# A vision tower's expert stage: pair sums of two heads per VectorE operation, and a negation folded into the log-sum

### What does this kernel compute?

```python
sim = jnp.einsum('btphn,hkpn->pbthk', q, keys)      # two sets of 64 key similarities for each of 4 heads
sc, ix = jax.lax.top_k(sim, KPH)                    # KPH = 8
sx, sy = (sc[0], sc[1])
all_sc = (sx[..., :, None] + sy[..., None, :]).reshape(b, t, H, KPH * KPH)
...
scores, pk = jax.lax.top_k(all_sc, KPH)
idx = jnp.take_along_axis(all_ix, pk, axis=-1)
de = down_embed[idx]
ue = up_embed[idx]
w = jnp.einsum('btd,bthkd->bthk', hidden_states, de)
w = jax.nn.silu(w) * jax.nn.softmax(scores, axis=-1)
experts_states = jnp.einsum('bthk,bthkd->btd', w, ue)
mlp = jax.nn.silu(hidden_states @ Wg + bg) * (hidden_states @ Wu + bu) @ Wd + bd
return mlp + experts_states
```

### What does the change do?

The four pair sums of a tile, one head each, become two operations of two heads each. The sum of exponentials and the log-sum stand between them, where before the third head's pair sum stood between those two short operations. The first operation now waits for the transfer that read head 1, and the second for the one that read head 3. The operation that negated the maximum goes; the log-sum operation computes `log_z * (-1) - best` in one. The counts that other engines wait for follow.

```diff
@@ -152,7 +152,6 @@
         grid = sb("grid", [128, PH, T8, T8])
         best = sb("best", [128, PH, T8])
         rel = sb("rel", [128, PH, T8])
-        neg_m = sb("neg_m", [128, PH])
         neg_lse = sb("neg_lse", [128, PH])
 
 
@@ -197,7 +196,7 @@
 
         b_names = ("stf_ready mvf_ready vef_ready rstdf_ready negmean_ready shift_ready hf_ready hxb_ready "
                    "hfT_ps hi_ready lo_ready sim_ps sims_ready e_ps gate_ps up_ps gate_ready "
-                   "up_ready silu_ready top_ready grid_ready best_ready rel_ready negm_ready erel_ready z_ready "
+                   "up_ready silu_ready top_ready grid_ready best_ready rel_ready erel_ready z_ready "
                    "log_ready lse_ready pair_ready epair_ready picked_ready mlp_ready hid_hi_ready hid_ready sum_ready rest_ready "
                    "low_done high_done last_ready coefT_ps wT_ready out_ps res_ready const_ready").split()
         q = {n: sem("b_" + n) for n in b_names}
@@ -288,7 +287,7 @@
         def copy_sims(act, t):
             act.wait_ge(q["sim_ps"], t + 1)
             if t >= 2:
-                act.wait_ge(q["pair_ready"], PH * (t - 1))
+                act.wait_ge(q["pair_ready"], 2 * (t - 1))
             act.activation(sims[:, t % 2, :, :, :].rearrange("p a b c -> p (a b c)"), ps_m[:, :],
                            ACT.Copy).then_inc(q["sims_ready"], 1)
 
@@ -352,7 +351,6 @@
 
         def relative(dve, t):
             dve.wait_ge(q["best_ready"], t + 1)
-            dve.tensor_scalar(neg_m[:, :], best[:, :, 0], -1.0, None, ALU.mult).then_inc(q["negm_ready"], 1)
             dve.tensor_tensor(rel[:, :, :], best[:, :, :],
                               best[:, :, 0:1].to_broadcast([128, PH, T8]),
                               ALU.subtract).then_inc(q["rel_ready"], 1)
@@ -1274,19 +1272,18 @@
 
                 def log_sum_exp(t):
 
-                    dve.wait_ge(q["negm_ready"], t + 1)
                     dve.wait_ge(q["log_ready"], t + 1)
-                    dve.tensor_tensor(neg_lse[:, :], neg_m[:, :], log_z[:, :], ALU.subtract).then_inc(q["lse_ready"], 1)
-
-                def pair_sums(t, n):
-
-                    if t and n == 1:
-                        dve.wait_ge(q["low_done"], 16 * t)
-                    if t and n == 3:
-                        dve.wait_ge(q["high_done"], 16 * t)
-                    dve.tensor_tensor(pair[:, n, :, :],
-                                      sims[:, t % 2, 0, n, 0:XR].unsqueeze(2).to_broadcast([128, XR, NK]),
-                                      sims[:, t % 2, 1, n, :].unsqueeze(1).to_broadcast([128, XR, NK]),
+                    dve.scalar_tensor_tensor(neg_lse[:, :], log_z[:, :], -1.0, best[:, :, 0],
+                                             ALU.mult, ALU.subtract).then_inc(q["lse_ready"], 1)
+
+                def pair_sums(t, half):
+
+                    heads = slice(2 * half, 2 * half + 2)
+                    if t:
+                        dve.wait_ge(q["high_done" if half else "low_done"], 16 * t)
+                    dve.tensor_tensor(pair[:, heads, :, :],
+                                      sims[:, t % 2, 0, heads, 0:XR].unsqueeze(3).to_broadcast([128, 2, XR, NK]),
+                                      sims[:, t % 2, 1, heads, :].unsqueeze(2).to_broadcast([128, 2, XR, NK]),
                                       ALU.add).then_inc(q["pair_ready"], 1)
 
                 def pick(t, n):
@@ -1349,11 +1346,9 @@
                         mlp(c - 1)
                     if now:
                         pair_sums(t, 0)
+                        head_sums(t)
+                        log_sum_exp(t)
                         pair_sums(t, 1)
-                        head_sums(t)
-                        pair_sums(t, 2)
-                        log_sum_exp(t)
-                        pair_sums(t, 3)
                     if t >= 1:
                         weights(t - 1)
                     if c - 1 < 2 * NP:
@@ -1432,7 +1427,7 @@
                 def shares(t, n):
 
                     act.wait_ge(q["lse_ready"], t + 1)
-                    act.wait_ge(q["pair_ready"], PH * t + n + 1)
+                    act.wait_ge(q["pair_ready"], 2 * t + n // 2 + 1)
                     act.activation(epair[:, n, :, :], pair[:, n, :, :], ACT.Exp,
                                    bias=neg_lse[:, n:n + 1]).then_inc(q["epair_ready"], 1)
 
```

### What did one profiled run look like?

The page is one execution under the profiler, slowest core; times in us unless marked ns, Lnnn a source line. Parts: engine busy times, 40 slices in busy tenths (PEclk is TensorE's granted clock), DMA queues, the critical chain, the costliest instruction groups (busy, mean ns, idle before and its releaser), DMA issues.

```text
span 656.5 us, 16516 instructions
## 1 busy us (share of the span) xinstructions
PE 621.2 (95%) x6312; PEld 559.7 (85%) x6312; DVE 560.3 (85%) x1163; ACT 388.5 (59%) x700; POOL 233.8 (36%) x430
## 2 busy tenths in 40 slices
PE   5699999999999998887999999999999999999976
PEld 2578888888888886677989999999999999999975
DVE  5858888888888888745999999999999999999993
ACT  2443635353544446437877778877777777777640
POOL 1457565656666665900322211212222222101110
PEclk9779999999999999898999999999999999999989
DMA  9761221313131301003344333344444433232430
GB/s 242 240 241 51 62 89 50 97 49 98 49 98 49 93 11 46 9 13 119 65 87 84 72 65 73 65 89 90 89 89 89 90 79 66 59 64 58 81 80 13
DMA packets 25643, 53.40 MB, mean 81 GB/s; under 512 B 3480, under 2 KB 14280, under 8 KB 24952
## 3 DMA queue, kind: packets, MB, share of 16 engines
q1 hardware_dynamic: 19528, 33.49, 16.1%
q0 software_dynamic: 5184, 18.88, 15.5%
q10 hardware_dynamic: 880, 0.36, 0.3%
HBM read 28.97 MB, written 4.85 MB: 52 GB/s over the span
## 4 chain that ended last, share of the span: by engine, by line
PE 51%; ACT 2%; DVE 1%; issue 1%; DVEq 0%; ACTq 0%
PE ps_o L1505 10%; PE ps_s L223 5%; PE ps_s L224 5%; PE ps_s L222 5%; PE ps_s L1494 5%; PE ps_yl L222 3%; PE ps_yl L224 3%; PE ps_yl L223 3%; PE ps_o L1479 3%; PE ps_o L1481 3%; PE ps_o L1480 3%; PE ps_x L265 1%; PE ps_x L266 1%; PE ps_x L267 1%; PE ps_x L254 1%
## 5 line engine op out<-in xcount | busy, mean ns | idle before, releaser
L1236 POOL DMA_DIRECT2D coef<-pair x36 | 31.8, 882 | 255.9 <-DVE pair L1300 216.1
L602 POOL TENSOR_TENSOR diag<-nident,mx 112x448 bf16<-112x448 f32 x88 | 85.1, 988 | 33.0 <-DVE mx L708 33.0
L1436 ACT ACTIVATE epair<-pair,neg_lse 128x1024 f32<-128x1024 f32 x76 | 81.2, 1140 | 17.8 <-DVE neg_lse L1279 17.8
L1287 DVE TENSOR_TENSOR pair<-sims 128x1024 f32<-128x1024 f32 x76 | 91.3, 1224 | 0.0
L1505 PE MATMUL ps_o<-up,wT 128*128 128x256 f32 x304 | 71.6, 391 | 5.0 <-DVE wT L1331 5.0
L904 ACT ACTIVATE kT<-ps_x,bk 128x112 f32<-128x112 f32 x44 | 13.2, 350 | 103.5 <-PE ps_x L1048 103.5
L1505 PEld LDWEIGHTS ps_o<-up,wT 128*128 128x128 f32 x304 | 59.5, 196 | 14.5 <-DVE wT L1331 5.5
L1389 ACT ACTIVATE gate<-ps_s,bg 128x256 f32<-128x256 f32 (+1 forms) x80 | 30.5, 469 | 53.3 <-PE ps_s L224 53.3
L708 DVE TENSOR_REDUCE mx<-ps_s 112x4 f32<-112x448 f32 x88 | 50.0, 612 | 2.5 <-PE ps_s L999 1.0
L222 PE MATMUL ps_yl<-hfT_hi,down_lo 128*128 128x256 f32 (+1 forms) x160 | 46.9, 293 | 5.4 <-ACT silu L1400 5.4
L1300 DVE SCALAR_TENSOR_TENSOR pair<-pair,best,epair 128x1024 f32<-128x1024 f32 x38 | 48.6, 1279 | 0.0
(11 more groups left out here) (164 smaller groups left out, 1944.4 us busy)
## 6 DMA issues: line engine op xcount, KB each, us to landing
coef<-pair POOLq DMA_DIRECT2D x36, 512.0 KB, 4.9
xT<-in_xT SPq DMA_DIRECT2D x22, 336.0 KB, 4.4
xin<-in_x SPq DMA_DIRECT2D x22, 336.0 KB, 4.7
hx<-h_dram SPq DMA_DIRECT2D x19, 128.0 KB, 3.7
hr<-h_dram SPq DMA_DIRECT2D x19, 128.0 KB, 3.5
h_dram<-h SPq DMA_DIRECT2D x21, 111.0 KB
out<-hr SPq DMA_DIRECT2D x18, 128.0 KB, 1.8
down<-in_down SPq DMA_DIRECT2D x1, 1024.0 KB, 7.3
```

The lines of the kernel that those rows point to most:

```text
L602: pool.tensor_tensor(diag[0:C, heads, :], nident[:, :].unsqueeze(1).to_broadcast([C, HB, C]), mx[:, heads].unsqueeze(2).to_broadcast([C, H ...
L1287: dve.tensor_tensor(pair[:, n, :, :], sims[:, t % 2, 0, n, 0:XR].unsqueeze(2).to_broadcast([128, XR, NK]), sims[:, t % 2, 1, n, :].unsquee ...
L1436: act.activation(epair[:, n, :, :], pair[:, n, :, :], ACT.Exp, bias=neg_lse[:, n:n + 1]).then_inc(q["epair_ready"], 1)
```

### How fast was the old version?

| what | value |
|---|---|
| median of 3 runs | 656.18 us (656.07 to 659.11) |
| profiled execution: time, and span of its trace | 658.29 us, 656.5 us |
| TensorE matmul busy in the span | 621.2 us (95%) |
| VectorE busy | 560.3 us (85%) |
| ScalarE busy | 388.5 us (59%) |
| GpSimd busy | 233.8 us (36%) |
| pair sums (76 operations of 128 x 1024) | 91.3 us, 1224 ns each |
| exponentials of the pair sums (76) | 81.2 us, 1140 ns each; idle ahead of them 17.8 us, ended by the negated log-sum |
| chain that ended last | TensorE 51%, ScalarE 2%, VectorE 1%, issue 1% of the span |

### What happened to the run time?

The kernel needs nearly the same time, 0.41% more.

The changed kernel takes 659.79 us (median of 9 runs, 658.59 to 660.52) beside 656.4 us before (9 runs, 655.99 to 659.11): a ratio of 1.0041, 95% interval 1.0026 to 1.0055. It is 0.4% slower, about 2.7 us by this ratio (1.7 to 3.6 by its interval); the medians alone lie 3.4 us apart. The profiled executions (spans 657.4 and 656.5 us) differ by less; that of before is one of its longer ones, and its first product with the `down` weights begins at 278.3 us, beside 276.7 us in the changed kernel.

The account below looks back on a forecast made before the run. TensorE was taken to bound the second stage. VectorE's 0.2 us saved against 0.5 us idle left about 0.3 us a tile within its slack, with about 0.3 us each way at the stage's ends: 656.3 us, between 654.8 and 658.3.

Parts of the forecast that it names:

- TensorE sets the pace of the second stage: Second stage: TensorE busy for all 18.16 us of a tile, VectorE for 17.50 us, ScalarE for 13.57 us.
- VectorE would stand idle about 0.5 us for the logarithm: Before the log-sum in each tile: with the third pair sum gone from the gap, VectorE waits about 0.5 us.
- its slack would take that up: VectorE in each second-stage tile: a net delay of about 0.3 us fits into some 0.7 us of slack.
- The VectorE work saved: Each second-stage tile: one short operation and two operation starts fewer, estimated at 0.2 us of VectorE work.
- ScalarE would begin its exponentials sooner: After the log-sum in each tile: exponentials, which waited 0.88 us, can begin about 0.5 us sooner.
- None of this shortens TensorE's work: Second stage: the changes on VectorE and ScalarE take nothing off TensorE's work, which sets the pace.
- only the start and the end of the stage could show the change: Second stage's two ends, where TensorE waits for VectorE: an effect of about 0.3 us each way.
- The strongest way to slower: Late logarithm: VectorE idles 1.2 us a tile, overruns slack by 0.3 us in about 17 tiles; slower by over 0.5%: 0.11.
- The sum for the changed order of work: Whole kernel: 656.3 us predicted, with chance 0.82 of staying within 0.5% of the time before.

### Why was the prediction wrong?

The main cause of the slower time is not in the order of work that the change edits but in the tensor that it deletes. Without `neg_m` the weights of the dense products lie 32 bytes lower, their distance from the activations `hfT` is no longer a multiple of 64 bytes, and TensorE then runs every group of 24 of these products with 256 columns that could be read at about 118 ns a product, where before 23 of 49 such groups went at about 113.5 ns. That makes 23 x 24 x 4.5 ns = 2.5 us, an estimate from one profiled execution of each kernel, beside about 2.7 us by the measured ratio 1.0041 (medians 656.4 and 659.79 us). With an unused 32-byte hole in the place of the deleted tensor, the changed kernel took 656.78 us, 0.9993 (0.998 to 1.0006) of the time before; with the old order of work and only the addresses moved, the kernel took 659.97 us, 1.0038 (1.0024 to 1.0051). That the distance counts, and not the place of the weights, two more kernels show: with the weights where they lay before and the activations moved by 32 bytes the ratio was 1.007 (1.0053 to 1.0087), and with both moved by 32 bytes 0.9985 (0.9975 to 0.9995).

Point by point:

- TensorE sets the pace of the second stage: right. In the middle of the stage it is busy without a gap before (36.12 us for two tiles) and after (36.45 us).
- VectorE would stand idle about 0.5 us for the logarithm, and its slack would take that up: right. It waits 0.46 us, and still waits 0.77 and 1.03 us for ScalarE's gates in two successive tiles. The kernel with the hole in the deleted tensor's place has the same wait (0.47 us) and no loss. The VectorE work saved was put at 0.2 us a tile and came to about 0.37 (34.10 to 33.35 us in two tiles).
- ScalarE would begin its exponentials sooner: right. Its wait ahead of them falls from 0.88 to 0.23 us a tile; it gains the kernel nothing, since TensorE does not wait for them.
- "None of this shortens TensorE's work", and so only the start and the end of the stage could show the change: this is the step that failed. It put the change of TensorE's own time in a tile at nothing, since the instructions stay the same. They do, but their operands moved, and the time for two tiles grew by 0.33 us (36.12 to 36.45 us) in the middle of the stage; in the kernel before, it was three quicker groups of the six in two tiles that had kept it lower.
- The strongest way to slower that was named, VectorE overrunning its slack at about 661 us, did not happen; that its time lies near the measured one is luck. The sum for the changed order of work, no measurable change, was right: with the old places kept by the hole, the interval (0.998 to 1.0006) holds 1.

What stays open: why, with a distance that is a multiple of 64, some groups of 24 products still go at 118 ns. The share of quick groups, those at about 113.5 ns, was 23 of 49 before, 22 of 49 with the hole in the deleted tensor's place and 41 of 49 with both operands moved to a multiple of 64. With the same places in memory, the new order of work made two of six groups in two tiles quick, where the old one made three. A group keeps one pace from its fourth product to its last, but what sets it was not tried.

### What carries over to other kernels?

A change that adds or deletes a small tensor moves everything allocated behind it, and that can be worth as much as the change itself; to time the change alone, keep the old layout with an unused tensor, and to time the layout alone, keep the old instructions and move the tensor. When a saturated TensorE takes longer for the same products at the same clock, compare the starts of successive products in the two timelines: the busy share and the list of waits do not show it. Then try the distance between the stationary and the moving operand as a parameter of its own.

### What did the runs show of the hardware that had not been expected?

The pace of a stream of weight loads and products (128 x 128 stationary, 256 columns moving, fp32r) depended on the place of one operand against the other: with the distance 32 bytes off a multiple of 64, all groups of 24 that could be read in four kernels went at 118.0 to 118.6 ns a product; with a multiple of 64, part of them, in three kernels, went at 113.3 to 114.7 ns and the rest at 117.7 to 117.8 ns. Only two distances, 32 bytes apart, were compared (both with multiples of 512 bytes added), so that the period of the effect is 64 bytes is a reading and not shown. With 128 columns moving, the last six groups of the stage went at 111.6 to 111.8 ns in all seven kernels: there the distance made no difference, and half the columns saved only some 2 ns beside the quick groups. The granted clock was 1.00 of full speed in both, in the two-tile stretches of before, after and the kernel with both operands moved.

The Trainium skill, page "TensorE: Matmul & The Clock Gate", section "Step-by-step: what each phase is for", says: "Loading the next tile's weights doesn't steal SBUF read bandwidth from the running matmul." No run here shows whether the two reads meet: the 4% between 113.5 and 118 ns hangs on where the one operand lies against the other, which that sentence does not lead one to expect, and its cause stays open.
